# A transformer block on one core: one TensorE visit per half unit, in place of two, for transposed maxima, PV and output transposes

**Trace summary.** How to read it: one execution, slowest core, us unless ns; L and a number is a source line. 1 busy time by engine, 2 the same in 40 slices (tenths; PEclk the granted TensorE clock), 3 DMA queues, 4 the chain that set the end, 5 groups by cost and what they waited for, 6 DMA issues and landing times. The chain is left out here.

```text
span 597.5 us, 12682 instructions
## 1 busy us (share of the span) xinstructions
PE 527.2 (88%) x4532; PEld 370.4 (62%) x4532; DVE 454.5 (76%) x1492; ACT 304.6 (51%) x607; POOL 173.7 (29%) x342
## 2 busy tenths in 40 slices
PE   0757859889999889999988999997989989999996
PEld 0446556556766557667656666674444677787884
DVE  4536837978988888889796888886763788779764
ACT  1330326657766566676665766764667232314040
POOL 2211011352222243222225222213382643223200
PEclk9996969999999899999998999999879999899999
DMA  7686262728459472674862637639884453414011
GB/s 213 218 106 96 41 79 73 94 35 114 66 77 114 110 99 39 89 103 68 155 83 45 94 62 100 93 46 160 302 286 163 65 152 51 138 26 133 26 70 72
DMA packets 47576, 62.08 MB, mean 104 GB/s; under 512 B 8248, under 2 KB 23928, under 8 KB 47514
## 3 DMA queue, kind: packets, MB, share of 16 engines
q1 hardware_dynamic: 47130, 60.22, 51.6%
q0 software_dynamic: 384, 1.05, 1.3%
HBM read 26.91 MB, written 8.66 MB: 60 GB/s over the span
## 5 line engine op out<-in xcount | busy, mean ns | idle before, releaser
L640 DVE CUSTOM_DVE_ANT_0 bank<-bank,tri 128x512 f32<-128x512 f32 (+3 forms) x512 | 240.7, 512 | 57.4 <-PE bank L368 53.6
L590 ACT ACTIVATE PR<-bank 128x512 f32<-128x512 f32 (+1 forms) x384 | 194.0, 528 | 86.8 <-PE bank L384 82.0
L754 POOL TENSOR_SCALAR_AFFINE_SELECT PR<-PR 128x256 f32<-128x256 f32 x256 | 95.1, 407 | 286.7 <-ACT PR L590 286.7
L368 PE MATMUL bank<-KS,QS 48*128 48x512 f32 (+3 forms) x512 | 144.1, 340 | 20.8 <-DVE MB L640 10.3
L384 PE MATMUL bank<-QS,KS 50*128 50x512 f32 (+3 forms) x512 | 140.0, 356 | 14.2 <-ACT PR L590 7.1
L445 PE MATMUL bank<-HT,WQ 64*128 64x512 f32 (+1 forms) x360 | 108.8, 407 | 7.4 <-issue 3.6
L368 PEld LDWEIGHTS bank<-KS,QS 48*128 48x128 f32 x512 | 88.9, 192 | 41.4 <-issue 18.0
L445 PE MATMUL bank<-HT,WK 64*128 64x512 f32 (+1 forms) x360 | 107.8, 406 | 0.5 <-DVE WK L1462 0.5
L384 PEld LDWEIGHTS bank<-QS,KS 50*128 50x128 f32 x512 | 83.4, 192 | 30.7 <-ACT PR L590 17.5
L424 PE MATMUL bank<-PR,V 128*17 128x512 f32 (+3 forms) x1024 | 86.1, 457 | 0.0
L449 PE MATMUL bank<-WV,HT 64*128 64x256 f32 x768 | 69.9, 302 | 2.3 <-DVE QE L676 1.2
(11 more groups left out here) (131 smaller groups left out, 539.8 us busy)
## 6 DMA issues: line engine op xcount, KB each, us to landing
QS<-QE SPq DMA_DIRECT2D x92, 128.0 KB, 4.7
KS<-KE SPq DMA_DIRECT2D x92, 128.0 KB, 6.5
ao_dram<-AO SPq DMA_DIRECT2D x16, 256.0 KB, 3.4
wm_late<-in_wmod SPq DMA_DIRECT2D x8, 512.0 KB, 7.1
AON<-ao_dram SPq DMA_DIRECT2D x4, 1024.0 KB, 8.6
X<-in_x SPq DMA_DIRECT2D x16, 256.0 KB, 7.0
out<-T SPq DMA_DIRECT2D x16, 256.0 KB, 2.0
XH<-in_x SPq DMA_DIRECT2D x3, 1024.0 KB, 8.2
```

The costliest lines, as they stand in the source:

```text
L368: mm = nc.tensor.matmul(MX[ring_bank[entry]][:, off:off + n], QS[rows(h, 48), f, j, qb * 128:(qb + 1) * 128], KS[rows(h, 48), f, j, 0:n], ...
L590: nc.scalar.activation(PR[:, gi, 2 * h + jj, FILL_OFF[s]:FILL_OFF[s] + n], ST[h][:, 0:n], ACT.Exp, scale=HD ** -0.5).then_inc(s_ex[h], 1)
L640: last = nc.vector.tensor_tensor_reduce(out=bank_[:, off:off + n], in0=bank_[:, off:off + n], in1=tri[:, L - n:L], scale=1.0, scalar=NEG, ...
L754: last = nc.gpsimd.affine_select(out=part, in_=part, compare_op=ALU.is_ge, fill=0.0, base=0, pattern=[[0, 2], [1, 128]], channel_multiplie ...
```

**Starting point.**

| what | before |
|---|---|
| median of 3 runs | 603.36 us (600.97 to 605.73) |
| profiled execution | 599.21 us, its span 597.5 us |
| TensorE busy | 527.2 us, 88% |
| VectorE busy | 454.5 us, 76% |
| ScalarE busy | 304.6 us, 51% |
| GpSimd busy | 173.7 us, 29% |
| granted TensorE clock, mean | 0.954 of full speed |
| L424, PV matmuls | 86.1 us, 1024 instructions |
| L435, output transposes (100 to 480 us) | 128 instructions, median 273 ns |

**Computes.**

```python
h = norm(x) * (1 + ca) + sa
q, k, v = heads(h @ Wq.T + bq), heads(h @ Wk.T + bk), heads(h @ Wv.T + bv)
att = softmax(where(causal, q @ k.T / sqrt(16), -inf))
x = x + ga * ((att @ v) @ Wo.T + bo)
h = norm(x) * (1 + cb) + sb
x = x + gb * (h @ W_base.T + b_base + lora(h, routed by softmax))
```

**Change tried.** The whole PV of a group and both kinds of transposes move into the visits of slots 1 and 7; those of slots 3 and 9 go. The transpose of the maxima now stands ahead of PV. ScalarE's copy PO to OE and VectorE's division of the output move from slots 4 and 10 to 2 and 8, and the ring order of the MX banks is changed to match.

```diff
--- before.py
+++ after.py
@@ -159,8 +159,8 @@
         for k in range(SLOTS):
             if u + 1 < NU:
                 ring += [("max", u + 1, k, h) for h in max_heads(k)]
-            if k in (3, 9) and u > 0:
-                ring.append(("out", 2 * u - 2 + k // 9))
+            if k in (1, 7) and u > 0:
+                ring.append(("out", 2 * u - 2 + k // 7))
     return ring + [("out", g) for g in (2 * NU - 2, 2 * NU - 1)]
 
 
@@ -509,20 +509,16 @@
         def pe_visit(pe, b, o, k, final, first):
 
 
-            if k == 1 and not first:
-                pe_pv(pe, b, 2 * o - 1, PV_ORDER[:2])
-            if k == 7 and o >= 0:
-                pe_pv(pe, b, 2 * o, PV_ORDER[:2])
             if k == 1 and o >= 0:
                 pe_max_transpose(pe, b, 2 * o + 1)
             if k == 7 and not final:
                 pe_max_transpose(pe, b, 2 * o + 2)
-            if k == 3 and not first:
-                pe_pv(pe, b, 2 * o - 1, PV_ORDER[2:])
+            if k == 1 and not first:
+                pe_pv(pe, b, 2 * o - 1, PV_ORDER)
                 pe_out_transpose(pe, b, 2 * o - 2)
-            if k == 9 and o >= 0:
-                pe_pv(pe, b, 2 * o, PV_ORDER[2:])
-            if k == 9 and not first:
+            if k == 7 and o >= 0:
+                pe_pv(pe, b, 2 * o, PV_ORDER)
+            if k == 7 and not first:
                 pe_out_transpose(pe, b, 2 * o - 1)
             if k == 11 and final:
                 pe_out_transpose(pe, b, 2 * o)
@@ -598,9 +594,9 @@
         def act_slot(act, b, o, k, last=False):
             final = last and o == 3
             first = isinstance(b, int) and 4 * b + o <= 0
-            if k == 4 and not first:
+            if k == 2 and not first:
                 act_out(act, b, 2 * o - 1)
-            if k == 10 and o >= 0:
+            if k == 8 and o >= 0:
                 act_out(act, b, 2 * o)
             for kind, arg, fill, oo in ended(o, k, last):
                 act_aux(act, b, kind, arg, fill, oo)
@@ -709,9 +705,9 @@
             if o < 0:
                 for kind, arg, fill, oo in evictions:
                     dve_aux(dve, b, kind, arg, fill, oo)
-            if k == 4 and not first:
+            if k == 2 and not first:
                 dve_out(dve, b, 2 * o - 2)
-            if k == 10 and not first:
+            if k == 8 and not first:
                 dve_out(dve, b, 2 * o - 1)
             if not final:
                 dve_max(dve, b, o + 1, k, max_heads(k)[0])
```

**After the run.** The kernel now needs 9.1% more time.

| what | before | after |
|---|---|---|
| median | 603.89 us (600.97 to 605.73) | 656.49 us (655.63 to 660.01) |
| ratio, with its 95% interval | | 1.091 (1.086 to 1.096) |
| span of the profiled execution | 597.5 us | 654.8 us |
| TensorE busy | 527.2 us | 548.4 us |
| TensorE not busy | 70.3 us | 106.4 us |

What follows compares the result with a forecast made beforehand. TensorE was taken to bound phase A, VectorE close behind. Per half unit, 0.4 us wait plus 0.2 starvation, less 0.2 saved switch and 0.2 absorbed, gives 0.2 us; times 31 groups, 6 us: 609 us, range 597 to 622.

Steps and rivals of the forecast that it cites:

- TensorE bounds phase A: Phase A: TensorE sets the pace, busy 24.95 of 25 us in batch 1, VectorE 21.91; a half unit lasts about 10.9 us.
- The saved switch: Visits of slots 1 and 7: one entry into PV and one exit fewer per half unit, saving 0.1 to 0.2 us.
- The leading transpose waits for the exponential: Start of the visits in slots 1 and 7: transposed maxima wait for head 1's exponential, costing TensorE about 0.4 us.
- The prediction's two terms: Per half unit: 0.4 us for the leading transpose's wait, less 0.2 us where ready work absorbs it.
- The short slot 3: Slot 3 loses its visit above the QE and KE evictions; scores and maxima of slots 4 and 5 should wait.
- all other starvation: Starved engines, long visit and short slots together: 0.2 us per half unit on average, as some fills back the slack.
- VectorE to idle over 1 us in the long visit: Merged visit of about 3.1 us: ring banks hold less than 2 us of maxima, so VectorE idles over 1 us.
- The strongest way to the other side: Each switch costs about 0.4 us, ring slack hides the rest: 31 x 0.3 us off, 594 us; faster by over 1%: 0.22.

**Why the prediction was wrong.**

The prediction was 609 us, with slower as the likeliest side. The side was right; the size, 6 us of loss for a measured 52.6, and the upper bound of 622 us were not. It summed by half units, the stretches between two transposes of the maxima, of which a unit has two. Point by point:

**TensorE bounds phase A.** Right. Before, it was busy for all of two successive halves (10.84 of 10.89 us and 11.36 of 11.36), so a wait put in front of it counts. The two halves take 10.9 and 11.4 us; the prediction gave the first length to both. With only the transpose of the maxima moved ahead of PV, and two visits kept, the kernel took 614.4 us against 601.05.

**The saved switch, put at 0.1 to 0.2 us a half unit.** Right, at its lower end: one visit of 3.10 us in place of 1.42 and 1.79 saves 0.11 us, some 3 us in all if each of 31 visits saves as much.

**The leading transpose waits for the exponential, 0.4 us, of which 0.2 is absorbed.** The mechanism was right and the term too small. The wait is 0.53 to 0.63 us, and in regular units none of it was absorbed: with this order alone a unit grew by 1.3 us for two such waits, and the kernel by 13.3 us, or 0.43 us for each of 31 visits. The prediction's two terms leave 0.2 us. As TensorE was busy for all of these halves before, no slack was there to take the wait.

**The short slot 3, put with all other starvation at 0.2 us a half unit.** This is the step that failed. The prediction named the right place, that ScalarE's and VectorE's evictions of QE and KE (q and k out of the projection banks) run beneath the visit of slot 3, and gave the durations of these evictions, but put the stall at the size of a remainder, without adding up what ScalarE has to do first. ScalarE must make its copy of the output (0.60 us), two short exponentials (0.38 each), two evictions (0.68 each) and one long exponential (0.60), some 3.3 us in all, before the scores of slot 4 can be written, and it starts on them only when the long visit ends. Measured, TensorE waits 1.06 us for the exponential and 0.71 us for the projection bank behind slot 3, and 0.46 us behind slot 9, where there are no evictions. That is 2.2 us a unit, or 1.1 a half unit, in place of 0.2. From 100 us to the end of phase A its waits for the exponential before scores come to 29.3 us, against 5.8 before, those before the transposes to 15.7, against none, and those for VectorE's eviction of KE to 9.2, against 0.6. Merging the visits in slot 1 alone cost 36.5 us, in slot 7 alone 16.1 us. With the evictions of q and k in the changed kernel cut to 64 of 512 columns the time fell from 656.5 to 632.3 us. The prediction also expected VectorE to idle over 1 us in the long visit; it idled 2.35. And with eight matrix products of no use put into slot 3, which TensorE runs in about 1.2 us, it fell to 641.7 us: the work took the place of idle time, and the low clock behind it went.

**The clock.** The prediction left it out. Before, the regular units of phase A ran at the full 2.4 GHz. After, nearly every regular unit has a stretch of about 3.4 us at 0.50, the 1.2 GHz level, that begins behind the stall of slot 3 while TensorE is busy again. From 100 us to about the last transposed maxima (450 us before, 500 us after) the time at half clock went from 23.4 to 64.0 us. Over the whole profiled execution TensorE is busy 21.2 us longer on the same work, beside the 36.1 us that it idles longer. What a stretch costs is seen in the run with the visits merged in slot 1 alone: two like halves with the same 1.77 us of idle time took 13.77 us at full clock and 16.50 with two such stretches, 1.37 us for each. With the transpose put between the halves of PV a like pair took 12.69 and 14.05 us, 1.36 us for one. The Trainium skill, in "TensorE: Matmul & The Clock Gate", section "What's actually happening", describes a gate on the array's clock that opens or closes by how busy the array has been of late. The trace agrees in the regular units, since the level falls there only behind the stall (two nearly idle stretches of 1.06 and 0.71 us), and the run that fills the stall keeps it at 1.00. The section "Terms" of the same page puts the penalty at the throttled time times the share of the clock that is missing; for 3.4 us at half clock that is an estimate of 1.7 us, and the measured 1.37 us is less, so the measurement is used here.

**The sum, by a regular unit.** Two waits before the transposes (0.53 and 0.63), 1.06 and 0.71 behind slot 3, 0.46 behind slot 9, and 1.37 for the clock, less 0.2 for two saved switches, make 4.6 us. Measured, a unit grows from 22.2 to 27.0 us, by 4.8. About 0.2 us of it isn't assigned. The nine units between the seams account for about 40 us of the loss; the others grow by less.

**The main cause** of the 52.6 us is that the evictions of q and k lost their cover. The visit of slot 3 was that cover: while TensorE ran half of PV and the output transposes there, ScalarE and VectorE evicted q and k. Moved into slot 1, the same work makes one long visit in which both engines run dry (2.69 and 2.35 us idle), and leaves slot 3 so short that TensorE meets their backlog. The stall and the half clock behind it (1.06, 0.71 and 1.37 us) are 3.1 of the 4.8 us that a regular unit loses, and merging in slot 1 alone cost 36.5 of the 52.6 us. The other named part is the wait of the leading transpose, 13.3 us measured alone.

**The strongest way to the other side**, a switch cost of 0.4 us, did not arise: the switch was worth 0.11 us.

What stays open: how the 24 us that the short evictions gave back divide between ScalarE's and VectorE's part, as only both were shortened together; what part of the stall is due to ScalarE's copy of the output, which the change moved from behind the evictions to 0.60 us of work ahead of them, as no run moves it alone; and why, of two halves with the same idle time, one loses the clock and the other doesn't.

**What to carry to other kernels.**

A visit to other work is not only a switch to be saved; where the engine that sets the pace is kept busy while others evict, it is their cover. Before work is moved, list what the other engines do beneath it, add up their durations from the end of the new, longer visit to the instruction that TensorE waits for, and put that number in the sum. If idle gaps come up in a stream that was dense (here 1.06 and 0.71 us close together), price a stretch at half clock with them.

**What the runs showed of the hardware.**

The full clock of a dense TensorE stream was lost with short gaps. With 2.39 to 2.46 us idle in a half of about 14.7 us, the longest single gap 1.06 us, nearly every regular unit had a stretch of about 3.4 us at 1.2 GHz. With 1.77 us idle, some halves of one execution kept the full clock (12.69 us) and others lost it (14.05 us). With 1.28 us idle in a half of 13.28 us no drop was seen between 250 and 340 us. A stretch of 3.4 us at half clock made a half 1.36 to 1.37 us longer. Adding useless matrix work of 1.2 us a unit made the kernel faster by 15 us: it filled idle time and kept the clock up.
